# Part of the output product woven into the last attention heads, its first two rows paired, and three smaller reorderings, in an attention and feed-forward layer

### What is the reference?

```python
# x: (2, 4096, 2048); 16 heads of 128; H = 8192
def attn(h):                                  # h = layernorm(x)
    q, k, v = h @ wq.T + bq, h @ wk.T + bk, h @ wv.T + bv
    # the ring of 4 equal steps gives plain softmax attention, per head:
    a = softmax(q k^T / sqrt(128)) v          # over 4096 keys
    return a @ wo.T + bo

x = x + layernorm(attn(layernorm(x)))         # y
up = silu(z @ W1.T) * (z @ W3.T)              # z = layernorm(y)
out = y + layernorm(fwht(up) @ W2.T)          # fwht: Walsh-Hadamard over 8192
```

### What was edited?

- Row 0 of the output product over the first 12 heads (48 matmuls) is woven, one matmul per key tile, into the last 48 key tiles. Its four quarters go through banks 6 and 7, and VectorE adds the bias and keeps each in a new buffer `early`; the later part of row 0 covers heads 12 to 15 and gets `early` added in place of the bias. The loads of `Wo` start earlier.
- After the last key tile TensorE does row 0 over heads 12 to 14, then row 1 over heads 0 to 14 (into banks 6, 4, 5, 7), with the row sums of head 15 between its second and third quarter, and after the normalisation of head 15 that head's matmuls of both rows.
- `y_transposes` and `turned` of a row come one row later; rows 6 and 7 are both transposed after P1 and P2 of f = 0, and `turned(6)` stands in ScalarE's last iteration ahead of `root(n2)`.
- The values product of a head's key tile 0 moves from step t = 1 to step t = 2.
- A fold more on VectorE at the end of each head joins the two halves of the tree, and the row sums take 8 matmuls in place of 16.
- In the projection, `token_sum(n, 3)` moves from ahead of the new group's first two totals to behind them.

```diff
@@ -137,6 +137,7 @@
 
     Wo = at("Wo", 4 * 8192, BF16, 32)
     bo = at("bo", D, F32, 96)
+    early = [at(f"early{c}", 512, F32, 120 + 2 * c) for c in range(4)]
     YB = at("YB", 16 * SP, BF16, 104)
     YT = at("YT", 3 * 4096, BF16, 136)
     ar = [at(f"ar{i}", D, F32, 160 + 8 * i) for i in range(2)]
@@ -292,6 +293,8 @@
         s_bo = sem("s_bo")
         s_xo = sem("s_xo")
         s_om = sem("s_om")
+        s_pm = sem("s_pm")
+        s_pe = sem("s_pe")
         s_oev = sem("s_oev")
         s_nmr = sem("s_nmr")
         s_y = sem("s_y")
@@ -385,6 +388,14 @@
         def last_halves(r):
             return [(0, D)] if r < 7 else [(0, D // 2), (D // 2, D)]
 
+
+
+        BEGIN = 14 * TAU + 16
+        EARLY = 12
+
+        def output_bank(i, c):
+            return bank((6, 4, 5, 7)[c] if i == 1 else c)
+
         def hst_done(e, k):
             e.wait_ge(s_hst[k % 4], 16 * (k // 4 + 1))
 
@@ -430,7 +441,7 @@
                 e.dma_start(out=bo[:, :], in_=brow[0:1, :].partition_broadcast(128)).then_inc(s_bo, 16)
                 for c in range(4):
                     for z in range(4):
-                        e.wait_ge(s_sc, TAU * 14 + 4 * (4 * c + z))
+                        e.wait_ge(s_sc, TAU * 14 + (z if c == 0 else 3 * (4 * c + z) - 8))
                         e.dma_start(out=Wo[:, c * 8192 + z * 2048:c * 8192 + (z + 1) * 2048],
                                     in_=wo_bf[c, :, z * 2048:(z + 1) * 2048]).then_inc(s_wo[c], 16)
                 e.wait_ge(s_nrm, NH)
@@ -784,20 +795,40 @@
                     if steps[-1] == 7:
                         last.then_inc(s_pj, 1)
 
+                def early_output(m):
+                    c, k = divmod(m - BEGIN, EARLY)
+                    if k == 0:
+                        e.wait_ge(s_wo[c], 16 * 4)
+                        if c < 2:
+                            e.wait_ge(s_bc, 4 * NB)
+                            e.wait_ge(s_be, 3 * NB)
+                            e.wait_ge(s_nrm, EARLY)
+                        else:
+                            e.wait_ge(s_pe, c - 1)
+                        if c == 1:
+                            e.wait_ge(s_rc, 14)
+                        if c == 3:
+                            e.wait_ge(s_rc, 15)
+                    x = e.matmul(bank(6 + c % 2), attnT[:, k * SP:k * SP + 128], Wo[:, c * 8192 + k * 512:c * 8192 + (k + 1) * 512],
+                                 start=(k == 0), stop=(k == EARLY - 1))
+                    if k == EARLY - 1:
+                        x.then_inc(s_pm, 1)
+
                 def row_sums(h):
-                    e.wait_ge(s_tree, 14 * (h + 1))
+                    if h == 14:
+                        e.wait_ge(s_pe, 2)
+                    if h == 15:
+                        e.wait_ge(s_pe, 4)
+                    e.wait_ge(s_tree, 15 * (h + 1))
                     if h + 1 < NB:
                         e.wait_ge(s_be, 3 * (h + 1) + 1)
                     else:
                         e.wait_ge(s_be, 3 * NB)
                     if h >= 1:
                         e.wait_ge(s_rc, h)
-                    f0 = 2 * (h % 2)
-                    for f in range(2):
-                        src = R[f0 + f].ap().rearrange("p (q s) -> p s q", s=8)
-                        for s in range(8):
-                            last = e.matmul(bank(7)[:, s:s + 1], src[:, s, :], sb_ones[:, 0:1],
-                                            start=(f == 0 and s == 0), stop=(f == 1 and s == 7))
+                    src = R[2 * (h % 2)].ap().rearrange("p (q s) -> p s q", s=8)
+                    for s in range(8):
+                        last = e.matmul(bank(7)[:, s:s + 1], src[:, s, :], sb_ones[:, 0:1], start=(s == 0), stop=(s == 7))
                     last.then_inc(s_rs, 1)
 
                 def values(m):
@@ -820,9 +851,14 @@
                         scores(m + 1)
                     if h < NB:
                         woven(h, t)
-                    if t == 10 and h >= 1:
+                    elif BEGIN <= m < BEGIN + 4 * EARLY:
+                        early_output(m)
+                    if t == (14 if h == NH - 1 else 10) and h >= 1:
                         row_sums(h - 1)
-                    if m >= 1:
+
+                    if t == 2:
+                        values(m - 2)
+                    if m >= 1 and t != 1:
                         values(m - 1)
                 values(NH * TAU - 1)
 
@@ -833,31 +869,35 @@
 
                 def output_part(i, c, heads):
                     for k in heads:
-                        last = e.matmul(bank(c), attnT[:, k * SP + i * 128:k * SP + (i + 1) * 128],
-                                        Wo[:, c * 8192 + k * 512:c * 8192 + (k + 1) * 512], start=(k == 0), stop=(k == NH - 1))
+                        last = e.matmul(output_bank(i, c), attnT[:, k * SP + i * 128:k * SP + (i + 1) * 128],
+                                        Wo[:, c * 8192 + k * 512:c * 8192 + (k + 1) * 512],
+                                        start=(k == (EARLY if i == 0 else 0)), stop=(k == NH - 1))
                     return last
 
-                for i in range(8):
-                    if i == 0:
-                        e.wait_ge(s_nrm, NH - 1)
-                        for c in range(4):
-                            if c == 2:
-                                row_sums(NH - 1)
-                            e.wait_ge(s_wo[c], 16 * 4)
-                            output_part(0, c, range(NH - 1))
-                        e.wait_ge(s_nrm, NH)
-                        for c in range(4):
-                            output_part(0, c, [NH - 1]).then_inc(s_om, 1)
-                        e.wait_ge(s_oe, NH)
-                        e.wait_ge(s_oa, NH)
-                        e.wait_ge(s_rc, NH)
-                    else:
-                        for c in range(4):
-                            if c == 1 and i >= 2:
-                                y_transposes(i - 2)
-                            e.wait_ge(s_oev, 4 * (i - 1) + c + 1)
-                            output_part(i, c, range(NH)).then_inc(s_om, 1)
-                y_transposes(6)
+                e.wait_ge(s_nrm, NH - 1)
+                for c in range(4):
+                    output_part(0, c, range(EARLY, NH - 1))
+                e.wait_ge(s_pe, 3)
+                output_part(1, 0, range(NH - 1))
+                e.wait_ge(s_oe, NH)
+                e.wait_ge(s_oa, NH)
+                output_part(1, 1, range(NH - 1))
+                row_sums(NH - 1)
+                output_part(1, 2, range(NH - 1))
+                e.wait_ge(s_rc, NH)
+                output_part(1, 3, range(NH - 1))
+                e.wait_ge(s_nrm, NH)
+                for i in range(2):
+                    for c in range(4):
+                        output_part(i, c, [NH - 1]).then_inc(s_om, 1)
+                for i in range(2, 8):
+                    for c in range(4):
+                        if c == 1 and i >= 3:
+                            e.wait_ge(s_oev, 8)
+                            y_transposes(i - 3)
+                        e.wait_ge(s_oev, 4 * (i - 1 if i > 2 else 0) + c + 1)
+                        output_part(i, c, range(NH)).then_inc(s_om, 1)
+                y_transposes(5)
 
 
 
@@ -903,6 +943,7 @@
                             e.wait_ge(s_oev, 30 + 2 * w)
                         up_product(f, "P2", w, 2 * w + 1)
                     if f == 0:
+                        y_transposes(6)
                         y_transposes(7)
                         e.wait_ge(s_fT, 8)
                     for w in range(2):
@@ -1101,8 +1142,10 @@
                 for i in range(8):
                     n1, n2 = 32 + 2 * i, 33 + 2 * i
                     root(n1)
-                    if i >= 1:
-                        turned(i - 1, YB, i - 1, s_ytp, s_ytev)
+                    if i >= 2:
+                        turned(i - 2, YB, i - 2, s_ytp, s_ytev)
+                    if i == 7:
+                        turned(6, YB, 6, s_ytp, s_ytev)
                     root(n2)
                     e.wait_ge(s_nmr, i + 1)
                     if i >= 1:
@@ -1310,6 +1353,9 @@
                         e.wait_ge(s_const, 16 * 2)
                     for w in range(2):
                         total(w, 0, 2)
+                    if n > 0 and d == FIRST[POS[n]]:
+                        e.wait_ge(s_mm, PM * d)
+                        token_sum(n, 3)
                     if n < 3 and kind == "k":
                         m = 8 * (n + 1) + 2 * i
                         x_stats(m)
@@ -1332,9 +1378,6 @@
                         token_sum(n + 1, 2)
                     if ahead:
                         last_weights(c + 1)
-                    if group_ends:
-                        e.wait_ge(s_mm, PM * (d + 1))
-                        token_sum(n + 1, 3)
 
 
                 def block_sums(b):
@@ -1385,6 +1428,12 @@
 
                 e.wait_ge(s_memset, 4)
                 block_sums(0)
+
+                def early_out(c):
```

(19 more changed lines are left out.)

### Where does the old version spend its time?

One profiled execution on the slowest core, in us unless ns is written; L12 is line 12 of the kernel. 1 busy time (PEld: TensorE's weight loads), 2 busy tenths in 40 slices (PEclk: granted clock), 3 DMA queues, 4 the chain that ended last, 5 costly groups with the idle time before them and its releaser, 6 DMA issues.

```text
span 2883.2 us, 45989 instructions; the slowest of 8 cores (2848.6 to 2883.2 us)
## 1 busy us (share of the span) xinstructions
PE 2784.0 (97%) x15072; PEld 1444.6 (50%) x15072; DVE 1681.0 (58%) x2449; ACT 1097.6 (38%) x1654; POOL 69.7 (2%) x132
## 2 busy tenths in 40 slices
PE   6999999999999999999999999999999999999997
PEld 5556766666844444444344344444444444444443
DVE  6556455554366666666666656665675767433444
ACT  3323222232288888888922322333333321000003
POOL 0000000000000000000100000000000000000000
PEclk9999999999999999999988899999999999999998
DMA  8977697765445455322553656686665674745458
GB/s 206 232 154 173 159 214 202 194 178 172 118 107 110 96 118 106 96 67 70 158 125 118 130 88 96 107 160 103 117 121 88 130 141 146 162 94 114 75 131 264
DMA packets 75523, 392.14 MB, mean 136 GB/s; under 512 B 9376, under 2 KB 9376, under 8 KB 50080
## 3 DMA queue, kind: packets, MB, share of 16 engines
q0 software_dynamic: 19200, 178.79, 36.9%
q1 hardware_dynamic: 56096, 210.41, 23.3%
HBM read 462.51 MB, written 96.53 MB: 194 GB/s over the span
## 4 chain that ended last, share of the span: by engine, by line
PE 86%; DVE 5%; DMA 4%; issue 3%; ACT 2%; DVEq 0%; SPq 0%; ACTq 0%; POOLq 0%
PE ps L874 27%; PE ps L677 22%; PE ps L949 13%; PE ps L742 6%; PE ps L812 6%; PE ps L781 5%; PE ps L836 4%; ACT P L1076 2%; PE ps L621 1%; DVE R L1397 1%; DMA xe<-x_all 1%; PE ps L884 1%; PE ps L641 1%; DMA raw<-wvb 1%; DMA raw<-wkb 1%
## 5 line engine op out<-in xcount | busy, mean ns | idle before, releaser
L1076 ACT ACTIVATE P<-ps 128x1024 bf16<-128x1024 f32 x512 | 520.0, 1026 | 106.0 <-PE ps L742 63.9
L874 PE MATMUL ps<-YB,uraw 128*128 128x512 bf16 x1488 | 331.9, 380 | 0.0
L812 PE MATMUL ps<-P,VB 128*128 128x512 bf16 x1024 | 304.4, 379 | 14.4 <-DVE Oun L1371 13.0
L1137 ACT COPY us<-ps 128x512 f32<-128x512 f32 x192 | 112.6, 587 | 449.4 <-PE ps L874 449.4
L1032 ACT COPY sc<-ps 128x256 f32<-128x256 f32 (+1 forms) x258 | 112.8, 437 | 435.0 <-PE ps L677 401.8
L1397 DVE TENSOR_TENSOR R<-P,P 128x1024 bf16<-128x1024 bf16 x256 | 176.7, 691 | 172.4 <-ACT P L1076 165.3
L1535 DVE TENSOR_TENSOR us<-ps,us 128x512 f32<-128x512 f32 x192 | 131.1, 690 | 213.6 <-ACT us L1137 114.9
L874 PE MATMUL ps<-YT,uS 128*128 128x512 bf16 x1024 | 234.8, 383 | 3.0 <-DVE YT L1455 3.0
L874 PEld LDWEIGHTS ps<-YB,uraw 128*128 128x128 bf16 x1488 | 145.8, 98 | 176.1 <-issue 2.5
L742 PE MATMUL ps<-QT,km 128*128 128x512 bf16 x768 | 228.1, 379 | 4.3 <-ACT P L1076 2.7
L949 PE MATMUL ps<-comb,hs 128*128 128x512 bf16 x896 | 223.1, 379 | 1.3 <-ACT hs L1127 1.3
(11 more groups left out here) (167 smaller groups left out, 3903.5 us busy)
## 6 DMA issues: line engine op xcount, KB each, us to landing
uraw<-w POOLq DMA_DIRECT2D x31, 2048.0 KB, 16.8
xf<-x_all SPq DMA_DIRECT2D x28, 1024.0 KB, 10.4
draw<-w2b POOLq DMA_DIRECT2D x13, 2048.0 KB, 15.9
raw<-wvb POOLq DMA_DIRECT2D x11, 2048.0 KB, 16.6
vd<-stg SPq DMA_DIRECT2D x16, 1024.0 KB, 16.0
VB<-vd SPq DMA_DIRECT2D x16, 1024.0 KB, 10.5
raw<-wkb POOLq DMA_DIRECT2D x6, 2048.0 KB, 19.3
kd<-stg SPq DMA_DIRECT2D x12, 1024.0 KB, 10.6
```

What stands on the lines that cost most here:

```text
L812: last = e.matmul(bank(4 + hh), VB[h % 2][:, t * 128:(t + 1) * 128], P[m % 4][:, hh * 512:(hh + 1) * 512], start=(t == 0), stop=(t == TAU ...
L874: last = e.matmul(bank(b), left, token_part(p, YB, YT, kj, 0, 512), start=(p in ("P1", "P2", "P7") and kj == 0), stop=(kj == 7), skip_grou ...
L1076: e.activation(P[m % 4][:, :], ps[m % 2][:, :], AF.Exp, bias=EXP_SHIFT, scale=EXP_SCALE).then_inc(s_exp, 1)
```

### What were the times without the change?

| | |
|---|---|
| measured, median of 3 | 2860.68 us (2859.72 to 2864.23) |
| the profiled execution | 2884.7 us, span of its slowest core 2883.2 us |
| TensorE matmul busy | 2784.0 us, 97% of the span |
| VectorE busy | 1681.0 us, 58% |
| ScalarE busy | 1097.6 us, 38% |
| span and mean granted TensorE clock, core 3 | 2883.2 us, 0.981 |
| the same, core 2 | 2881.6 us, 0.983 |
| the same, core 7 | 2860.3 us, 0.990 |
| the same, core 0 | 2848.6 us, 0.993 |

### Faster or slower?

New time over old: 0.9949, so faster.

The kernel after the change takes 2847.62 us (median of 4 runs, 2844.93 to 2848.57) against 2860.27 us before (median of 4): 12.7 us less, a ratio of 0.9949 with a 95% interval of 0.9934 to 0.9964.

What follows compares the result with a forecast made beforehand. The prediction took TensorE to bound the kernel almost everywhere, 97% busy. Gains of about 23 us, less 5 for the output and feed-forward-start stage and 4 for the clock, gave about 14 us faster: 2846 us, range 2832 to 2862.

Steps and rivals of the forecast that it cites:

- first values product put off by one step: Heads: putting off each head's first values product hides about 11 of 13.0 us waiting for VectorE's copy of `bank(4)`.
- Row sums of 8 matmuls: Heads: eight fewer of the 16 row-sum matmuls give 0.46 us a head, some 6 us.
- `token_sum` behind the first totals: Projection: moving `token_sum(n, 3)` behind the first totals removes 5.6 us of three group starts.
- The woven matmuls: Last 48 key tiles: ScalarE sets the pace by little, so the added matmul gives about 2 us back.
- The stall ahead of row 3: Output product: rows 0 and 1 reach VectorE together, stalling TensorE near 11 us; the stage ends about 5 us longer.
- the 48 matmuls taken out: Output product: the weaving takes 48 matmuls out, at 0.216 us each, worth 10 us.
- The wait for the last head's result: End of the heads: the 4.3 us wait stays, because row sums still stand ahead of only 30 matmuls.
- The start of the feed-forward part: Start of feed-forward: `turned(6)` ahead of `root(n2)` costs about 2 us more.
- The clock: After the stall ahead of row 3: a lower clock costs an estimated 4 us.
- the strongest way to a slower time: Output product, slowest core: 0.81 clock held after the stall costs about 25 us, ending at 2868 us; slower overall 0.12.

Runs made afterwards that it cites:

- the three small reorderings alone: Kernel before with only first values put off, one fold more with 8 row-sum matmuls, and `token_sum` later: 2840.6 us, ratio 0.9931.
- the output part alone: Kernel before with only row 0 woven, row 1 ahead and transposes a row later: 2864.8 us, ratio 1.0015.

### Why was the prediction right, and where it was not?

The change made the kernel 12.7 us faster, 2847.62 against 2860.27 us (ratio 0.9949, 0.9934 to 0.9964). The forecast was 2846 us, with a range of 2832 to 2862. The time agrees more closely than its parts: gains and costs were each put too high by about 3 us, and that they cancelled is luck.

**The main cause: TensorE no longer waits at the start of each head.** The forecast said that TensorE bounds the heads and waits 13.0 us there for the copy of `bank(4)`, and that a first values product put off by one step hides some 11 us. With the first values product put off alone the kernel took 2843.8 us (ratio 0.995, 0.9933 to 0.9967), with the head stage at 643.2 us in place of 655.7 and the wait at 1.0 us in place of 13.0. Right, and 1.5 us larger than said.

**Row sums of 8 matmuls.** Said: 6 us. The head stage went from 643.2 to 637.2 us when the fold and the later `token_sum` were added; the latter acts ahead of the heads. Right in mechanism and size: the row sums of a head fell from 0.92 to 0.44 us, and VectorE, 59% busy, takes the fold with TensorE's wait for it in the heads still at 1.0 us. Fifteen times 0.48 would be 7.2 us; where the other 1.2 went was not looked for.

**`token_sum` behind the first totals: the mis-sized term.** Said: 5.6 us, all of the three waits of TensorE for the first totals at the starts of the projection's groups. The row was misread: its three waits are two group starts of 2.2 us and one of 1.2 us at 125 us that is none, and the third group start stands in another row, a wait of 2.2 us for `QT`. So 6.6 us stood there, on every core, and all of it went (but for 0.3 us on one core). But at two of the three starts TensorE then waits 2.9 us for `xn`: `token_sum(n, 3)` takes 2.20 us on VectorE and now stands ahead of the token statistics and of `xn`. Only the last group, which has no `xn` to make, kept its gain. From 200 to 780 us the waits for VectorE on core 0 fell from 6.6 to 5.9 us; on the other cores, which had waited another 0.7 to 1.5 us for `xn` before, the gain is 1.1 to 2.2 us. So the move gives about 1.5 us and not 5.6, and the projection's own length, 787 to 796 us from core to core before and after, cannot show it. That is the step that failed: the forecast read which wait ends, and not what the moved instruction now stands ahead of.

**The woven matmuls.** Said: 2 us given back in the last 48 key tiles. With the three small reorderings alone the heads take 637.2 us, with the whole change 640.7: 3.5 us. With the output part alone they take 3.3 us more than before. Too small by 1.5 us. The step held that ScalarE sets the pace of a key tile there. By the starts of the last 48 exponentials on core 0, a key tile took 1.04 us with the three small reorderings alone, where TensorE's four matmuls of 0.216 us need 0.86, and 1.12 us with the whole change, where its five need 1.08. So with the fifth matmul TensorE, and no longer ScalarE, sets the pace in those 48 tiles.

**The stall ahead of row 3.** Said: rows 0 and 1 reach VectorE together, it needs about 13 us a row, and TensorE, with 14 us of work, stands still for near 11 us, which eats the 10 us of the 48 matmuls taken out. Measured: a wait of 9.7 us on core 0 (9.0 to 11.4 from core to core), VectorE's rows 13.5 and 12.3 us apart, and an output product of 121.1 us (median of the cores) where the four cores that did not stand at 0.81 had 120.4 to 123.0 before. TensorE's work lasted 17.4 us and not 14, as the 8 matmuls over the last head stand ahead of row 2's 64 and the clock was low for part of them; and VectorE needed 26.6 us and not 25. When three quarters of VectorE's second statistics of rows 0 and 1 were left out, 3.6 us of its work, the wait fell to 6.3 us and the stage on core 0 from 121.4 to 118.1 us; that names VectorE's work on two rows in a row as the cause. Sixty-four matmuls took 13.81 us before, 216 ns each, so the 48 are worth 10.4 us, and the stall is nearly the same size. The Trainium skill ("TensorE: Matmul & The Clock Gate", Back-to-back issue gap) gives about 216 ns as the gap of an isolated matmul of 512 columns at the full clock and about 131 ns for a sustained stream with weight loads; this stream, which has a weight load for each matmul, agrees with the first figure and not with the second.

**The wait for the last head's result.** Said: it stays, because the row sums still stand ahead of only 30 matmuls. Measured on core 0: 3.2 us before, 2.2 us after. Right; the row of matmuls that was put in front stands ahead of the row sums, not in the wait.

**The start of the feed-forward part: nearly the right size, wrong step.** Said: 2 us, because ScalarE copies row 6 of the transposed rows (`turned(6)`) ahead of row 7's second root. Measured: from 27.9 to 30.8 us, so 2.9. But in the kernel after, that root began 1.08 us after `turned(6)` was done, because it waited for VectorE, so `turned(6)` was not what bound it. (With row 6 transposed ahead of P1 and P2 again the stretch took 31.7 us; there TensorE had a new wait of 5.2 us ahead of P1.) What bound it first is the one `yn` buffer: a row's `yn` now waits for transposes that come a row later, and the next row's first root stands behind it on ScalarE. Row 6's root came at 1544.22 us on core 0, at the end of an activation of `yn` that had waited 6.42 us for the transposes, and VectorE reached row 7's last quarter 3 us after TensorE had finished it. ScalarE's timeline of the kernel after:

```profile
1542.22 2.09 ACT L1154 ACTIVATE yn<-ar,sb_st 128x2048 bf16<-128x2048 f32 x1 [6.42 <-PE ps L632]
1544.22 0.18 ACT L1039 ACTIVATE sb_st<-sb_st 128x1 f32<-128x1 f32 x1
```

With the root taken ahead of `yn`, VectorE was on time for row 7, and the stretch fell to 29.8 us only, because then `turned(6)` did hold the second root (VectorE waits 1.91 us for it in place of 0.47). The forecast's reason is the second of two in series.

**The clock.** Said: an estimated 4 us after the stall, for which no source was given. On core 0 TensorE stands still from 1466.7 to 1476.4 us; the granted clock is 1.00 at first, 0.50 from 1470.9 to 1481.1, and 1.00 again behind that (the columns are the window, its length, TensorE busy and matmuls, weight loads, VectorE, ScalarE, GpSimd, granted clock, DMA share, GB/s):

```profile
1466.70:1470.90 4.20, 0.00 (x1) 0.00 (x0) 3.46 (x6) 0.20 (x1) 0.00 (x0) 1.00 0.27 113
1470.90:1476.40 5.50, 0.00 (x0) 0.03 (x1) 4.80 (x11) 0.20 (x1) 0.00 (x0) 0.50 0.64 147
1476.40:1481.10 4.70, 4.70 (x12) 1.63 (x13) 4.29 (x8) 0.00 (x0) 0.00 (x0) 0.50 0.69 275
1481.10:1500.00 18.90, 18.90 (x113) 9.58 (x112) 10.86 (x19) 6.27 (x8) 0.00 (x0) 1.00 0.37 112
```

0.50 is the lower of the two levels, 1.2 GHz. More than half of it fell into the time in which TensorE stood still anyway. The 16 matmuls behind the stall took 5.95 us in place of 3.45, so it cost 2.5 us: the right step, put too high by 1.5 us. Stall and low clock together, 12.2 us, are more than the 10.4 us of the matmuls taken out. The rest of the balance on core 0 is small: the wait for the last head's result is 1.0 us shorter, its row sums 0.5 us, the transposes of one row, 0.9 us, now come behind the stage, and 3.4 us at 0.50 behind the wait for the last head, which this core did not have before, cost about 1.7 us. That adds up to 1 us longer; measured are 120.6 and 121.4 us.

No core of the profiled execution after held 0.81 through the output product, so the strongest way to a slower time did not come. Its price of 25 us was right: the slowed cores before took 22 us more than the others in the output product and 3.7 in the up product. But 25 on top of 2846 is 2871; the 2868 that was given is near it only if the 4 us for the clock are dropped (2867).

**The sum.** Forecast: 23 us of gains less 9 us. By stages: the gains were 12.5 us for the first values, 6.0 for the row sums and about 1.5 for `token_sum`, 20 us in all; the costs 3.5 us for the woven matmuls, nothing clear of the scatter for the output product and 2.9 us at the start of the feed-forward part, 6.4 us in all. That makes 13.6 us, against 12.7 measured. The gains were overstated by 3 us, by 4 at `token_sum` less what the first values gave more; the costs were overstated by as much, because the output product with its clock was put 5 us longer and stayed as it was, while the woven matmuls and the start of the feed-forward part cost 2.4 us more than said. The output product's part of the change does not pay: alone it took the kernel to 2864.8 us (ratio 1.0015, 1.0003 to 1.0027), and the three small reorderings without it took 2840.6 us (ratio 0.9931, 0.9908 to 0.9953).

### What carries over to other kernels?

What paid here was small: a product put off by one step, behind the wait that it had stood in. Matmuls woven into an earlier stage shorten the later one only if the engine that empties its results keeps up: here two rows of results delivered at once gave a stall of 9.7 us and a low clock behind it, and the two ate all that the weaving had freed. When an instruction is moved out of one wait, ask what it now stands ahead of on its own engine, and whether someone waits for that. A single buffer whose reader was moved later delays everything that its writer's engine has queued behind it, and such waits can sit in series, as here, so that undoing one may show only the next.

### What was not expected of the hardware?

In the profiled execution before, cores 2 to 5 ran the output product at a granted clock of 0.81, a level between the two usual ones, while cores 0, 1, 6 and 7 never stood at it; the stage took 143.3 to 143.8 us in place of 120.4 to 123.0. On cores 2 to 5 the level held from about 1476 to 1638 us, but for some 10 us at 0.5, and so into the next stage. Cores 3 and 0 before, from 1500 to 1560 us (TensorE busy and matmuls, weight loads, VectorE, ScalarE, GpSimd, granted clock, DMA share, GB/s):

```profile
1500.00:1560.00 60.00, 60.00 (x266) 26.73 (x265) 36.35 (x62) 13.67 (x21) 0.00 (x0) 0.81 0.40 125
```

```profile
1500.00:1560.00 60.00, 60.00 (x327) 29.18 (x326) 44.89 (x78) 18.61 (x29) 0.00 (x0) 1.00 0.47 146
```

Both are busy all the time, with 266 against 327 matmuls. The Trainium skill ("TensorE: Matmul & The Clock Gate", Seeing it yourself) tells of a peak-current limit that takes a whole die to 13/16 of the clock, 81.2%, once three of its cores run dense matmuls. The level agrees with this trace. Its extent does not: on each die two cores of four were slowed, and all eight ran dense matmuls in the other stages too, with a mean granted clock of 0.981 to 0.993 over the whole span. What set it off is not shown by any run here, and none of the other profiled executions' output stages was as long (at most 125.5 us).
